# Deeper pair pipeline, joined value products and a new order at three joints of a two-layer decoder

### Which function is being tuned?

```python
# self-attention, 16 heads of 16
qkv = _layernorm(x) @ Wqkv_w.T + Wqkv_b            # q, k, v
attn = softmax(einsum('bthd,bshd->bhts', q, k) / sqrt(16))
x = x + einsum('bhts,bshd->bthd', attn, v).reshape(b, s, d) @ out_w.T + out_b
# latent attention, 16 heads, latent width 64; kv_r is the rotated ctx
q_big = rope(einsum('bshk,hkq->bshq', (_layernorm(x) @ Wq.T).reshape(B, S, 16, 128), w_kc_q))
q_r = einsum('bshq,hqr->bhsr', q_big, W_qr)
k_r = einsum('bld,hdr->bhlr', kv_r, W_kr)
attn = softmax(einsum('bhsr,bhlr->bhsl', q_r, k_r))
ctx_c = einsum('bhsl,bld->bhsd', attn, kv_r)
x = x + einsum('bhsd,hkd->bshk', ctx_c, w_kc_kv).reshape(...) @ Wo.T
# experts: 8 of width 128, the best 2 by softmax, and a shared one of width 512
h = _layernorm(x)
x = x + sum_e combine_e * (silu_and_mul(h @ w_gate_up[e]) @ w_down[e]) + silu_and_mul(h @ w_sh_gate_up) @ w_sh_down
```

### What was edited?

- Self-attention: transposes follow the scores by three pairs instead of two (`BEHIND`), and the exponentials have a ring of eight places instead of six (`RING`). The four parts of the next batch's projection stand at pairs 0, 2, 3, 4 of a batch instead of 0 to 3; the output projection stands at pair 5 instead of 4, the turn of the normalised rows still at 7. The first batch's three projections go to three banks instead of one, and do not wait for ScalarE between them.
- Joint to the latent attention: the last latent tile of chunk 0 comes ahead of the last output projection, the first query product ahead of the turn of the last batch, tile (2, 1) behind the first scores. The last batch's low part is made by VectorE from the bank, and its high part comes without the copy to `HT`; GpSimd adds the first rotated parts ahead of the last batch's power.
- Latent steps: for the first 13 of 16 chunks the value products of both steps stand together, behind the scores of the odd step, with one copy; the transposed exponentials have two places.
- Experts: the first half of the down weights gets tensors of its own, its high part is made ahead of the last layer norms and its low part between two additions of the latent output; the order of the unit weights' splits is changed. The rest of the diff (moved tensors, ring indices) follows from these.

```diff
-OUT_AT = 4
+OUT_AT = 5
+BEHIND = 3
+RING = 8
+PROJECTED = (0, 2, 3, 4)
...
+JOINED = CHUNKS - 3
...
+def attended_by(s):
+
+    return s // 2 + 1 if s < 2 * JOINED else JOINED + s - 2 * JOINED + 1
...
-        l_pT = work[:, 6656:7680].rearrange("p (j l t) -> p j l t", j=2, l=TB)
+        l_pT = work[:, 6656:8704].rearrange("p (n j l t) -> p n j l t", n=2, j=2, l=TB)
...
+        AB_first = [b[:, :].rearrange("p (m t) -> p m t", m=KT) for b in (bank[1], bank[4], bank[5])]
...
# GpSimd
...
+                if n == 0:
+                    nc.gpsimd.tensor_tensor(l_rot[:, 0, :], l_pr[:, 0, :], l_pr[:, 2, :], ALU.add)
+                    pool.wait_ge(ac_mm, KT * B)
+                    nc.gpsimd.tensor_tensor(l_rot[:, 1, :], l_pr[:, 1, :], l_pr[:, 3, :], ALU.add)
+                    pool.wait_ge(lb_rot, 3)
+                else:
+                    nc.gpsimd.tensor_tensor(l_rot[:, 0:2, :], l_pr[:, 0:2, :], l_pr[:, 2:4, :], ALU.add)
...
+            rotated(0)
             ln_power(4, B - 1, 0)
-            rotated(0)
-            latent_input_lo(B - 1)
             rotated(1)
...
-                if s >= STEPS - 2:
-                    unit_lo(2 * (s - STEPS + 2))
-                    unit_lo(2 * (s - STEPS + 2) + 1)
+                if s == STEPS - 2:
+                    unit_lo(0)
+                    unit_lo(1)
...
-            for u in range(4, 9):
+            for u in range(2, 6):
                 unit_lo(u)
+            layer_norm_lo(1)
             ln_power(5, 2)
-            for u in range(9, UNITS):
+            for u in range(6, 11):
                 unit_lo(u)
             ln_power(5, 3)
-            pool.wait_ge(ln_h, ln_before(5, 3) + 1)
-            for b in range(1, B):
-                layer_norm_lo(b)
+            pool.wait_ge(eg_ok, 8)
+            layer_norm_lo(2)
+            unit_lo(11)
+            layer_norm_lo(3)
...
# VectorE
...
+                if BEHIND <= K < ALL + BEHIND:
+                    v.wait_ge(at_mm, 2 * (K - BEHIND) + 2)
+                    nc.vector.tensor_copy(a_pT[:, 2 * ((K - BEHIND) % 4) + 1], AT[1]).then_inc(at_od, 1)
...
+            rope_mixed(0)
             attend_self(B - 1)
             ln_stats(4, B - 1, 0)
-            rope_mixed(0)
             ln_apply(4, B - 1, 0)
             rope_wide(1, 0)
             rope_wide(1, 1)
+            v.wait_ge(ln_ht, 5 * B)
+            last_batch = slice((B - 1) * S, B * S)
+            nc.vector.tensor_tensor(x_lo[:, :, last_batch], bank[3][:, :].rearrange("p (k t) -> p k t", k=KT),
+                                    x_hi[:, :, last_batch].bitcast(F32), ALU.subtract).then_inc(xl_ok, 1)
+            query_lo(0)
             rope_mixed(1)
-            query_lo(0)
             rope_wide(2, 0)
...
             add_latent(4)
+            down_weights_lo(0)
             add_latent(5)
...
# ScalarE
...
-                    if n == 2 * K and b and k == 3:
+                    if n == 2 * K and b and k == 4:
                         context_columns(b - 1, 1)
-                    if n == 2 * K and k == 7:
-                        context_columns(b, 0)
-                if b < B - 1 and k < 3:
-                    next_columns(b + 1, k)
+                    if n == 2 * K and b and k == 0:
+                        context_columns(b - 1, 0)
+                if b < B - 1 and k in PROJECTED[0:3]:
+                    next_columns(b + 1, PROJECTED.index(k))
                 if 1 <= b < B and k == LN_AT:
                     latent_columns(b - 1, bank[1])
                 if A_AT <= K < A_AT + 4:
                     fused_hi((K - A_AT) // KT, (K - A_AT) % KT)
+                if K == ALL:
+                    nc.scalar.copy(lat_hi[:, :], latT[:, :]).then_inc(lat_r, 1)
...
+            def chunk_attended(n):
+
+                p, c = chunk(n)
+                act.wait_ge(lv_mm, n + 1)
+                nc.scalar.copy(l_cT[:, p, 2 * S * c:2 * S * c + 2 * S], LC[:, :, :].rearrange("p n t -> p (n t)")).then_inc(lc_ok, 1)
...
+            act.wait_ge(ln_tr, ln_before(4, B - 1) + 1)
+            nc.scalar.copy(x_hi[:, :, S * (B - 1):S * B], bank[3][:, :].rearrange("p (k t) -> p k t", k=KT)).then_inc(ln_ht, 1)
             query_hi(0)
...
-                    for u in ((0, 1), (2, 3), (4, 5, 6, 7), (8, 9, 10, 11))[s - STEPS + 2]:
+                    for u in ((0, 1), (), (2, 3, 4, 5), (6, 7, 8, 9, 10, 11))[s - STEPS + 2]:
...
+            act.wait_ge(ld_6, 16)
+            act.wait_ge(lb_mm, TILES * CHUNKS)
+            down_weights_hi(0)
             layer_norm_hi(2)
             unit_tanh(0, 0)
-            act.wait_ge(ld_6, 16)
             act.wait_ge(lf_mm, NT)
-            down_weights_hi(0)
...
# TensorE
...
-                if kind:
+                if kind and (b or kind == 3):
                     pe.wait_ge(a_ok, 3 * b + kind)
                 elif not b:
                     pe.wait_ge(ln_ht, ln_before(3, 0) + 1)
+                    pe.wait_ge(fo_read, B)
                 else:
...
+                            ins = mm((AB if b else AB_first[kind])[:, m, :], a_w[:, k, kind * D + m * P:kind * D + m * P + P], HT[:, k, b * S:b * S + S],
...
-            for K in range(ALL + 3):
+            for K in range(ALL + BEHIND + 1):
                 b, k = divmod(K, PAIRS)
                 if K < ALL:
                     pair_scores(K)
-                if 2 <= K <= ALL + 1:
-                    pair_turn(K - 2)
-                if b < B - 1 and k < 4:
-                    project(b + 1, k)
+                if BEHIND <= K < ALL + BEHIND:
+                    pair_turn(K - BEHIND)
+                if b < B - 1 and k in PROJECTED:
+                    project(b + 1, PROJECTED.index(k))
                 if 1 <= b < B and k == OUT_AT:
                     pe.wait_ge(av_ok, min(b + 2, B))
                     project_out(b - 1, AB)
                 if 1 <= b < B and k == LN_AT:
                     pe.wait_ge(ao_read, b)
                     ln_turn(4, b - 1, bank[1], 0, 0)
-                if K >= 4 and K % 2 == 0:
-                    quad_values(K // 2 - 2)
+                if K >= BEHIND + 2 and (K - BEHIND) % 2 == 0:
+                    quad_values((K - BEHIND) // 2 - 1)
                 if K == ALL:
                     pe.wait_ge(as_exp, H1 * B)
                     latent_tile(0, 0)
-                if K == ALL + 1:
+                if K == ALL + 2:
                     pe.wait_ge(ln_ht, ln_before(4, B - 2) + 1)
                     latent_tile(0, 1)
+            latent_tile(0, 2)
             project_out(B - 1, AB_last)
...
+            def value_products(s):
...
+            def chunk_values(n):
+
+                pe.wait_ge(lt_ok, 4 * n + 4)
+                if n:
+                    pe.wait_ge(lc_ok, n)
+                value_products(2 * n)
+                value_products(2 * n + 1).then_inc(lv_mm, 1)
+
+            def step_values(s):
+
+                pe.wait_ge(lt_ok, 2 * s + 2)
+                pe.wait_ge(lc_ok, attended_by(s - 2))
+                value_products(s).then_inc(lv_mm, 1)
...
-            latent_tile(0, 2)
             latent_tile(1, 0)
             latent_tile(1, 1)
             pe.wait_ge(ao_read, B)
+            latent_query(0)
             ln_turn(4, B - 1, bank[3], 0, 0)
-            latent_query(0)
             latent_tile(1, 2)
             latent_tile(2, 0)
-            latent_tile(2, 1)
             pe.wait_ge(lat_r, 2)
             pe.wait_ge(ln_ht, 5 * B)
             pe.wait_ge(at_ev, ALL)
@@ -2432,7 +2487,11 @@
             for s in range(STEPS + 2):
                 if s < STEPS:
                     step_scores(s)
-                if s >= 2:
+                if s == 0:
+                    latent_tile(2, 1)
+                if s >= 3 and s % 2 and (s - 3) // 2 < JOINED:
+                    chunk_values((s - 3) // 2)
+                if s - 2 >= 2 * JOINED:
                     step_values(s - 2)
                 if 1 <= s <= STEPS:
                     step_turn(s - 1, 0)
```

More of the change, by code:

```diff
@@ L294, in decoder @@
         lat = sb("lat", [P, NT, XC])
+        with ExitStack() as late:
+            shared_lo = passing(late, "shared_lo", [P, SF, D], F32R)
         latT = sb("latT", [P, T])
@@ L344, in decoder @@
         a_q = work[:, 0:1024].rearrange("p (j m t) -> p j m t", j=2, m=KT)
-        a_k = [work[:, at:at + 1024].rearrange("p (o m t) -> p o m t", o=2, m=KT) for at in (1024, 7744)]
+        a_k = [work[:, 1024:2048].rearrange("p (o m t) -> p o m t", o=2, m=KT),
+               o_w[:, H0 // 2:H0 // 2 + 4, :].rearrange("p (o m) t -> p o m t", o=2)]
         a_vT = work[:, 2048:2560].rearrange("p (m t) -> p m t", m=KT)
@@ L350, in decoder @@
                  .rearrange("p o (g c) -> p o g c", g=4)[:, :, :, 0:D1] for n in range(TB * KT)] for at in (2560, 3616)]
-        a_p = work[:, 4672:7744].rearrange("p (n t s) -> p n t s", n=6, t=TB)
+        a_p = work[:, 4672:4672 + RING * TB * S].rearrange("p (n t s) -> p n t s", n=RING, t=TB)
         a_cT = HN[:, TB:2 * TB, :]
```

(53 more changed lines are left out.)

35 lines of the change are left out of this document (12 added, 23 removed).

### Where does the old version spend its time?

The page is one execution under the profiler, slowest core; times in us unless marked ns, Lnnn a source line. Parts: engine busy times, 40 slices in busy tenths (PEclk is TensorE's granted clock), DMA queues, the critical chain, the costliest instruction groups (busy, mean ns, idle before and its releaser), DMA issues.

```text
span 930.5 us, 16788 instructions
## 1 busy us (share of the span) xinstructions
PE 885.0 (95%) x5636; PEld 743.0 (80%) x5636; DVE 609.8 (66%) x1621; ACT 480.9 (52%) x1582; POOL 357.0 (38%) x304
## 2 busy tenths in 40 slices
PE   5999999999999999998999987899999999989998
PEld 4899999999999888786666655577777767789997
DVE  6577776777765375532556776766676753488887
ACT  3655655656562022334787782466666664443332
POOL 2243343333330010003456685667776663720000
PEclk9999999999999999999999999999999999989999
DMA  4011010110224103300000000000100110000000
GB/s 133 32 32 63 31 63 31 42 51 31 74 95 143 68 1 135 160 35 1 1 1 2 1 2 1 0 2 1 61 31 1 46 46 1 1 1 13 12 11 11
DMA packets 12277, 34.11 MB, mean 37 GB/s; under 512 B 2680, under 2 KB 7800, under 8 KB 11200
## 3 DMA queue, kind: packets, MB, share of 16 engines
q1 hardware_dynamic: 12224, 33.42, 10.2%
HBM read 32.36 MB, written 1.05 MB: 36 GB/s over the span
## 4 chain that ended last, share of the span: by engine, by line
PE 81%; DVE 8%; ACT 4%; POOL 3%; issue 3%; DMA 0%; SPq 0%; DVEq 0%; POOLq 0%; ACTq 0%
PE bank L1890 14%; PE bank L2407 7%; PE bank L2311 7%; PE bank L2000 5%; PE bank L2346 5%; PE bank L1902 4%; PE bank L2487 3%; PE bank L1938 3%; PE bank L2370 3%; PE bank L2381 3%; PE bank L2391 3%; PE bank L2359 3%; PE bank L1926 3%; PE bank L1913 3%; POOL work L742 2%
## 5 line engine op out<-in xcount | busy, mean ns | idle before, releaser
L690 POOL TENSOR_TENSOR norm<-norm,half 128x8 f32<-128x8 f32 x32 | 52.6, 1643 | 142.4 <-DVE norm L903 142.4
L1890 PE MATMUL bank<-W_hi,H_hi 128*128 128x384 f32 x256 | 94.2, 368 | 0.7 <-DVE H_lo L887 0.7
L780 POOL TENSOR_TENSOR work<-work,l_rc 128x512 f32<-128x512 f32 x64 | 65.3, 1042 | 63.5 <-DVE l_rc L1260 63.5
L1890 PE MATMUL bank<-W_hi,H_lo 128*128 128x384 f32 x256 | 86.9, 339 | 0.0
L1890 PE MATMUL bank<-W_lo,H_hi 128*128 128x384 f32 x256 | 86.8, 339 | 0.0
L1734 ACT ACTIVATE work<-bank,l_nm 128x256 f32<-128x256 f32 x128 | 58.9, 472 | 48.6 <-DVE l_nm L1254 48.2
L742 POOL TENSOR_TENSOR work<-work,a_rc 128x512 f32<-128x512 f32 x64 | 65.3, 1041 | 47.0 <-DVE a_rc L1193 46.7
L1254 DVE TENSOR_REDUCE l_nm<-bank 128x2 f32<-128x512 f32 x64 | 41.2, 686 | 46.7 <-PE bank L2359 46.7
L1487 ACT COPY work<-bank 128x512 f32<-128x512 f32 x64 | 37.5, 587 | 55.2 <-PE bank L1913 55.2
L667 POOL TENSOR_TENSOR ln_r<-ln_var,half 128x2 f32<-128x2 f32 x24 | 16.8, 698 | 125.1 <-DVE ln_var L854 125.1
L1690 ACT ACTIVATE work<-bank,a_nm 128x256 f32<-128x256 f32 x128 | 60.0, 502 | 6.9 <-DVE a_nm L1189 6.6
(11 more groups left out here) (260 smaller groups left out, 2644.2 us busy)
## 6 DMA issues: line engine op xcount, KB each, us to landing
HN<-in_w_head SPq DMA_DIRECT2D x14, 512.0 KB, 3.2
work<-in_qkv_b SPq DMA_DIRECT2D x16, 192.0 KB, 3.5
o_w<-in_o_w SPq DMA_DIRECT2D x1, 2048.0 KB, 10.1
big<-in_wq SPq DMA_DIRECT2D x1, 2048.0 KB, 11.9
o_w<-in_wo_T SPq DMA_DIRECT2D x1, 2048.0 KB, 16.8
big<-in_e_gu SPq DMA_DIRECT2D x1, 2048.0 KB, 7.5
work<-in_wkc SPq DMA_DIRECT2D x1, 1536.0 KB, 7.2
big<-in_qr_T SPq DMA_DIRECT2D x1, 1536.0 KB, 6.6
```

The costliest lines, as they stand in the source:

```text
L690: nc.gpsimd.tensor_tensor(norm[:, 1, a, :], norm[:, 0, a, :], half[:, 0:NT], ALU.pow).then_inc(ss_pow, 1)
L780: nc.gpsimd.tensor_tensor(l_p[:, n], l_p[:, n], l_rc[:, n, :].unsqueeze(2).broadcast_to([P, TB, S]), ALU.mult).then_inc(lp_ok, 1)
L1890: ins = mm(PJ[t % 3][:, 0:3 * D0], x_part[:, k, cols], w_part[:, j, k, 0:3 * D0], start=(k == 0 and m == 0), stop=(k == KT - 1 and m == 2))
```

### What were the times without the change?

| | |
|---|---|
| median of three runs | 934.17 us |
| profiled execution, time / span | 932.5 / 930.5 us |
| TensorE products busy | 885.0 us (95%), mean granted clock 0.993 |
| VectorE / ScalarE / GpSimd busy | 609.8 / 480.9 / 357.0 us |
| chain that ended last | 81% TensorE, 8% VectorE, 4% ScalarE, 3% GpSimd |
| second self-attention | about 434 to 568 us |
| joint to the latent steps, 568 to 592 | TensorE 16.64 of 24 us |
| latent steps, 592 to 765 | TensorE 172.66 of 173 us |
| last steps and output, 765 to 800 | TensorE 31.99 of 35 us |
| experts' beginning, 800 to 835 | TensorE 30.72 of 35 us, clock 0.95 |

### What was expected?

The prediction took TensorE to set the time, so only its waits, half-clock stretches and group switches could be won. Its terms summed to -18.5 us, a little less for waits that move: 916 us, between 910 and 922.

### Did it help?

Faster: a run takes 1.7% less time than it did.

The changed kernel takes 918.71 us (median; 918.67 to 918.75), against 934.48 us for the kernel before, run beside it: a ratio of 0.9831, with a 95% interval of 0.9814 to 0.9848, or 15.8 us less. The forecast was 916 us, between 910 and 922.

The account below looks back on a forecast made before the run.

Parts of the forecast that it names:

- Entry to the self-attention: Second self-attention's start: projections wait 2.3 us for key columns, 1.2 for query columns; three banks remove most, -3 us.
- Depth of three pairs instead of two: Self-attention pairs: one more pair hides POOL's scaling (4.7 us of waits), -4; normalised rows asked for sooner, +1.5.
- Joint to the latent attention: Before the latent steps: query product and one tile fill two gaps, POOL drops a low part, normalisation chain stays, -5.
- Joined value products: Latent steps: one switch into and out of short groups less for each of 13 chunks, 0.2 us each, -2.5.
- Last steps: Last latent steps: TensorE's 2.0 us wait behind ACT's copy is removed by the second buffer, -1.5 us.
- Experts: Experts: 4.2 us down_lo wait and slow products cost about 6; VectorE's routing chain then binds, 1.2 us earlier; -4.
- The way to the slower side: Pairs and joints: ScalarE and VectorE answer late, each pair gains 0.5 us, joints reopen: about 938 us; chance of slower 0.02.

### Why was the prediction right, and where its terms were off?

The main cause of the measured outcome: TensorE is the engine that sets the time, busy for 95% of the span, and the change made the same 5636 products cheaper (877.0 us instead of 885.0) and their waits shorter (39.9 us instead of 45.5). Of the 8.0 us of products, 3.6 come from joined value groups, 2.6 from the pairs of the self-attention, above all transposes that no wait splits any more, and 1.3 from the experts, where no half clock follows the 4.2 us wait for the down weights any more. Of the waits, 2.9 us went at the first projections, 3.0 in the joint to the latent attention and 4.2 at the down weights, and 4.5 net came back elsewhere. The kernel went from 934.5 to 918.7 us, the forecast was 916.

The forecast's terms add up to -18.5 us. The spans of the profiled executions, against which the terms are measured below, differ by 13.6. The medians differ by 15.8; the profiled execution before, at 932.5 us, was among its fastest. So the forecast is nearer to the medians than the working behind it is to the traces: the joint, the last steps and the experts were put 6.6 us too large together, the other terms 2.2 too small, and the start, which the change does not touch, took 0.6 us more.

- Entry to the self-attention, three banks for the first projections instead of one: forecast -3 us, measured -3.4 (2.9 of waits, 0.5 of products). With one bank put back alone the kernel took 922.9 us, 4.2 more.
- Depth of three pairs instead of two: forecast -4 for GpSimd's scaling, +1.5 for rows that TensorE now comes for too early, together -2.5; measured -3.2 like for like (one latent tile of 1.5 us went from the joint to the pairs, and is counted where it was). Both halves are in the trace, and both in another size. No wait for the scaling is left of 4.7 us, but three waits of 0.97, 0.98 and 1.33 us for the normalised rows have come, and one of 1.5 us for the next batch's key columns that the forecast did not have: the waits together fell by only 0.6 us. The other 2.6 us are products, 2.4 of them transposes that are no longer split, which the forecast did not count. So that the sum of this term came out near is in part luck. With the depth and ScalarE's context copies put back alone the kernel took 925.8 us, with 6.7 us of waits for the scaling.
- Joint to the latent attention: forecast -5 us, measured -3.0 like for like. This is the first of three terms that were too large. The step said that the query product and a tile fill two gaps, which they did, and that the normalisation chain stays. The chain in fact became 4.3 us shorter (3.5 us from the addition to the row scaling instead of 7.8), TensorE's wait of 2.90 us for the rows went, and another wait grew in its place. Of the 4.3 us, 3.1 are contention: before, GpSimd's rotated additions ran beside VectorE's small normalisation steps, and two of these took 2.25 and 1.19 us instead of 0.16 and ended with the additions. The other 1.2 us are VectorE's own rotation, which moved ahead of the chain. With GpSimd's additions ahead of the power they are over by then; with that exchange alone undone the steps took 1.21, 1.18 and 1.19 us again, and the kernel 926.4 us, though there TensorE waited for the additions themselves (4.3 us) and not for the rows. Against the gain, VectorE now makes the low halves of the last input and of the first query (2.1 us) before the rotation that the next chunk needs, and TensorE waits 3.4 us for it (2.3 before). Behind that wait products run at 0.63 us instead of 0.40, as some did behind the shorter wait before the change; the products of the joint took as long as before, like for like.

VectorE, GpSimd and TensorE in the joint before the change:

```profile
572.09 2.25 DVE L864 TENSOR_TENSOR ln_t<-ln_t,ln_var 128x2 f32<-128x2 f32 x1
574.37 1.19 DVE L865 SCALAR_TENSOR_TENSOR ln_rstd<-ln_t,ln_r 128x2 f32<-128x2 f32 x1
```

```profile
571.94 2.38 POOL L772 TENSOR_TENSOR work<-work 128x1024 f32<-128x1024 f32 x1 [1.30 <-DVE work L1238]
574.28 1.26 POOL L773 TENSOR_TENSOR work<-work 128x512 f32<-128x512 f32 x1
```

```profile
576.47 0.63 PE L1844 MATMUL bank<-ident,HN 128*128 128x128 f32 x4 [2.90 <-DVE HN L868]
```

- Joined value products: forecast 0.2 us for each chunk and -2.5 in all, measured 0.28 us and -3.6. With no chunk joined the kernel took 922.7 us and the stretch 176.9 us, as before.
- Last steps: forecast -1.5 us for a second place of the transposed exponentials, measured +0.3 us. The step took the wait for ScalarE's copy to be one for a free place. It is one for the data: transposes, copy and values of the last steps follow each other with nothing between, as the lines below show, and 1.7 us of 2.0 are left there. Against these 0.3 us less, a wait of 0.60 us for normalised rows has come. It is a price of the early split of the down weights, which VectorE makes between two additions ahead of those rows: with that split late again it is gone.
- Experts: forecast -4 us of about 6 offered, measured -1.2 (-2.9 up to the first product with down weights, +1.7 behind it). The wait of 4.2 us went, and the products behind it took 1.3 us less. The step was right that VectorE's routing chain binds next, and too small in how much it takes back: a wait of 1.02 us for normalised rows ahead of it (gone too with the split late again), and two of 0.75 and 1.48 us for `act_lo` behind it. Ahead of the longer one, what GpSimd had left over (two layer-norm low parts and a weight unit) waits in the new order for the eighth gated product and falls on VectorE's split of the second half of the down weights, which takes 2.14 us instead of 1.22. The stretch from the last product to the end of the span is 0.8 us longer too (4.3 instead of 3.5), behind the issue of the last output transfer; its cause is open. With the first half split late again the kernel took 922.3 us, but only 1.8 us of that lie from the latent output on.

TensorE at the last step of the changed kernel:

```profile
781.26 1.09 PE L2416 MATMUL bank<-ident,work 128*128 128x128 f32 x8
783.36 1.08 PE L2424 MATMUL bank<-work,lat 128*64 128x256 f32 x8 [1.00 <-ACT work L1776]
```

VectorE's and GpSimd's timelines of the changed kernel at the split of the second half of the down weights, and the product of TensorE that waits behind it:

```profile
827.47 2.14 DVE L1383 TENSOR_TENSOR down_lo<-big,down_hi 128x1024 fp32r<-128x1024 f32 x1
829.53 0.41 DVE L1389 TENSOR_TENSOR act_lo<-work,act_hi 128x256 fp32r<-128x256 f32 x1
```

```profile
825.66 1.61 POOL L820 TENSOR_TENSOR UE_lo<-big,UE_hi 128x256 fp32r<-128x256 f32 x2
827.24 1.28 POOL L814 TENSOR_TENSOR E_lo<-HT,E_hi 128x512 fp32r<-128x512 f32 x1
```

```profile
830.00 0.38 PE L2546 MATMUL bank<-down_hi,act_hi 128*128 128x256 f32 x1 [1.48 <-DVE act_lo L1389]
```

The split starts while GpSimd's subtraction runs and is longer by about the time they overlap.

The way to the slower side that the forecast named was that ScalarE and VectorE answer later than TensorE asks, so that each pair gains 0.5 us of wait: about 938 us. It did not come about. When only the depth was put back and ScalarE's context copies were left at their new places, the kernel took 938.4 us, but by another way: four waits of 5.6 us in all for those copies, and half clock behind them. That the two numbers agree is chance.

What stays open is how the gain divides inside a stretch where two parts act together, above all between the depth and the new places of the projections. It is open too which of TensorE's half-clock stretches an execution gets: one and the same wait of 1.5 us at the first pairs was followed by half clock in three of the edited kernels, and not in the changed one or in the one with a single bank.

### What carries over to other kernels?

Where one engine is full, read its busy time for a fixed number of instructions as well as its waits: here 8.0 of 13.6 us were in products that cost less. A wait that the list gives to a copy may be for the data or for a free place, and a second buffer helps only in the latter case; look whether anything stands between the two dependent groups. And when a pipeline is made deeper, the small copies beside it must move with it: taking back one pair of depth cost 7.1 us with the copies placed for it, and 19.7 us with the copies left where the deeper pipeline had them.

### What did the runs show of the hardware?

Some of VectorE's instructions, here small steps on two SBUF operands, last until the GpSimd instruction beside them ends, however small they are. Three steps of 128 x 2 values took 1.21, 1.18 and 1.19 us and each ended with a GpSimd addition of 1.26 us; without them they took 0.16 us. The additions themselves kept their 1.26 us. The row scaling, with one SBUF tensor, took 1.51 us beside GpSimd's weight splits and 0.73 us alone. A subtraction of 128 x 256 values on two SBUF tensors took 0.95 us, with the end of a GpSimd subtraction beside it, instead of 0.41; the step behind it, with one operand in a bank, kept its 0.41 us beside the next one. The Trainium skill, GPSIMD Engine Reference, section 1 (Specifications), names contention with VectorE "in a 2-port perf mode or with two SBUF inputs"; these traces agree for two SBUF inputs, and add that a tiny instruction can pay for the whole of the other one. In which mode the row scaling runs they do not show.

TensorE's clock has two levels here, a granted 1.00 (2.4 GHz) and 0.50 (1.2 GHz), and it fell after TensorE had been idle: behind single waits of 4.2 and 3.4 us, behind 3 us in two waits, and in three kernels of five behind one of 1.5 us (a projection of 3.50 to 3.68 us instead of 1.99). Behind the wait of 4.2 us products of 256 columns show 0.41 instead of 0.28 us for some 4 us. The Trainium skill, TensorE: Matmul & The Clock Gate, section "What's actually happening", has the clock depend on how busy the engine has been recently; the traces agree, and show that a wait removed at such a place is worth more than its own length.
